# Negative parts of both activations written to the PSUM bank just read, and routing work at other places in the chunks

**Profile.** The page is one execution under the profiler, slowest core; times in us unless marked ns, Lnnn a source line. Parts: engine busy times, 40 slices in busy tenths (PEclk is TensorE's granted clock), DMA queues, the critical chain, the costliest instruction groups (busy, mean ns, idle before and its releaser), DMA issues.

```text
span 1901.1 us, 40865 instructions
## 1 busy us (share of the span) xinstructions
PE 1590.0 (84%) x10341; PEld 858.6 (45%) x10341; DVE 1490.0 (78%) x3641; ACT 1232.2 (65%) x4066; POOL 1056.0 (56%) x1052
## 2 busy tenths in 40 slices
PE   6998898898889889877407999998888888889884
PEld 1344344343334444334304555555555555555553
DVE  3588978888888888888815888897778778878775
ACT  4878877777877877776405777665555555555551
POOL 3116665676666667666773667554445554455452
PEclk9999998898999989987658999999999999999996
DMA  9346975676664756444227777797788888888886
GB/s 239 72 101 150 181 168 155 132 180 135 156 160 130 130 118 154 110 112 119 74 77 229 199 198 196 217 260 239 246 249 252 250 254 251 254 252 256 249 258 237
DMA packets 302206, 351.63 MB, mean 185 GB/s; under 512 B 48452, under 2 KB 252452, under 8 KB 295940
## 3 DMA queue, kind: packets, MB, share of 16 engines
q1 hardware_dynamic: 260644, 264.23, 53.5%
q0 software_dynamic: 41120, 85.81, 14.7%
q10 hardware_dynamic: 320, 0.33, 0.1%
HBM read 179.70 MB, written 180.01 MB: 189 GB/s over the span
## 4 chain that ended last, share of the span: by engine, by line
PE 40%; DVE 17%; issue 15%; POOL 10%; DMA 7%; ACT 5%; SPq 4%; DVEq 1%; POOLq 0%; ACTq 0%
PE bank L821 9%; PE bank L831 8%; POOL pairs_by_group L490 7%; DMA X<-weights_by_group 5%; PE bank L812 5%; PE bank L730 4%; POOL X L484 3%; PE bank L839 3%; PE bank L692 2%; PE bank L789 2%; SPq L546 2%; PE bank L740 2%; PE bank L763 2%; ACT SQR L955 1%; DVE N L1309 1%
## 5 line engine op out<-in xcount | busy, mean ns | idle before, releaser
L521 POOL DMA_INDIRECT results_by_pair<-X,PAIRNO x462 | 463.6, 1003 | 413.1 <-ACT X L980 324.6
L490 POOL DMA_INDIRECT pairs_by_group<-ROWS,idx x400 | 437.9, 1095 | 119.5 <-issue 114.4
L975 ACT ACTIVATE X<-bank,X 128x256 f32<-128x256 f32 x693 | 284.9, 472 | 85.9 <-PE bank L821 77.2
L821 PE MATMUL bank<-X 64*128 64x256 f32 x1848 | 274.9, 417 | 25.1 <-DVE X L1289 18.2
L484 POOL TENSOR_TENSOR X<-Z,X 128x448 f32 (+1 forms) x112 | 139.2, 1243 | 264.8 <-DVE Z L1266 246.8
L831 PE MATMUL bank<-X 128*64 128x256 f32 x1848 | 258.6, 402 | 1.1 <-DVE X L1289 1.1
L812 PE MATMUL bank<-ident,X 128*64 128x128 f32 x1848 | 159.0, 295 | 111.4 <-DMA X<-weights_by_group 110.8
L968 ACT ACTIVATE X<-bank 128x256 f32<-128x256 f32 x231 | 88.8, 384 | 235.2 <-PE bank L812 222.6
L730 PE MATMUL bank<-S,WB 128*128 128x448 bf16 x1008 | 230.9, 377 | 0.0
L821 PEld LDWEIGHTS bank<-X 64*128 64x128 f32 x1848 | 171.4, 194 | 78.8 <-issue 65.3
L1289 DVE TENSOR_SCALAR X<-bank,X 128x256 f32<-128x256 f32 x231 | 110.4, 478 | 112.7 <-PE bank L821 84.8
(11 more groups left out here) (209 smaller groups left out, 2959.9 us busy)
## 6 DMA issues: line engine op xcount, KB each, us to landing
X<-weights_by_group SPq DMA_DIRECT2D x231, 258.5 KB
X<-pairs_by_group SPq DMA_DIRECT2D x231, 134.0 KB
pairs_by_group<-PAD SPq DMA_DIRECT2D x15, 1742.0 KB, 21.2
X<-in_x_dram SPq DMA_DIRECT2D x16, 1568.0 KB, 8.0
block_output<-X SPq DMA_DIRECT2D x112, 224.0 KB, 2.4
ROWS<-block_output SPq DMA_DIRECT2D x16, 1568.0 KB, 14.7
Z<-results_by_pair SPq DMA_DIRECT2D x16, 1568.0 KB, 11.0
out_dram<-ROWS SPq DMA_DIRECT2D x16, 1568.0 KB
```

The costliest lines, as they stand in the source:

```text
L490: pool.indirect_dma_start(rows, bass.IndirectOffsetOnAxis(ap=idx[0:m, p.odd, k:k + 1], axis=0), ROWS[0:m, p.odd, k, :], None).then_inc(s_s ...
L521: pool.indirect_dma_start(done, bass.IndirectOffsetOnAxis(ap=PAIRNO[:, u, j:j + 1], axis=0), RES[:, u, j, :], None,).then_inc(s_back[u], 16)
L821: mm(hidden(q), WR[b, ring, q // 2 * P:(q // 2 + 1) * P], XT[b, ring % 2, :], start=True, stop=True).then_inc(s_h, 1)
L975: last = A(HB[:, ring % 2, q, :], hidden(q), ACT.Relu, bias=WR[:, ring, at:at + 1])
```

**Starting point.**

- median of 3 runs: 1911.46 us (1902.4 to 1915.39)
- the profiled execution: 1903.4 us, span 1901.1 us
- busy in the span: PE 1590.0, VectorE (DVE) 1490.0, ScalarE (ACT) 1232.2, GpSimd (POOL) 1056.0 us
- busy in 350 to 550 us: PE 176.70, DVE 167.14, ACT 152.89, POOL 124.94 us
- granted TensorE clock in 350 to 550 us: 0.91 of full speed
- busy in 1030 to 1901 us: PE 765.61, DVE 701.14, ACT 516.54, POOL 458.56 us

**Reference program.**

```python
x = x + _L0_conv_ref(_ln_c(x), ...)   # x: 32 images, 64 channels, 56 x 56
t = _to_tokens(x)
t = t + _L0_ffn_ref(_ln_t(t), ...)    # 8 experts, one per token, capacity 1.25
x = _from_tokens(t, x)

def rprelu(x, move, slope, bias):
    y = x + c(move)
    y = jnp.where(y > 0, y, c(slope) * y)
    return y + c(bias)

# _L0_conv_ref
out1 = x + move1_bias
out1 = conv(sign(out1), bin_weight(w3), 1, 1)          # 3 x 3
out1 = rprelu(x + bn(out1), prelu1_move, prelu1_slope, prelu1_bias)
out2 = out1 + move2_bias
out2 = conv(sign(out2), bin_weight(w_pw), 1, 0)        # 1 x 1
out2 = rprelu(bn(out2) + out1, prelu2_move, prelu2_slope, prelu2_bias)

# _L0_ffn_ref
idx = argmax(softmax(x @ gate_w + gate_b))             # expert of each token
pos = (cumsum(one_hot) * one_hot).sum(-1) - 1          # its place among that expert's tokens
```

**Change tried.** The negative part goes to columns 0 to 447 of the bank from which VectorE has just read the convolution (CONV for the first activation, PW for the second), and VectorE reads it there. TensorE may therefore write a bank again only when `s_q1` or `s_q2` has been counted, and no longer at `s_z1` or `s_z2`. The pieces of the routing, the scaling of rows, TensorE's totals (L795), prefixes (L771 to L779) and group prefixes (`group_piece`) stand at other places in the chunks, as the diff shows: piece 13, for instance, comes ahead of the second sum of chunk 6, and before it came after the last step of that chunk. The second stage takes its tiles from G1 and G2.

```diff
--- before.py
+++ after.py
@@ -133,9 +133,8 @@
         X2 = sb("X2", [P, TILES * P])
         ROWS = sb("ROWS", [P, 2, TILES, 3 * UNIT])
         SQ = sb("SQ", [P, 2, CW])
-        N1S = sb("N1", [P, 2 * CW])
-        N2S = sb("N2", [P, 2 * CW])
-        N1, N2 = (t[:].rearrange("p (k w) -> p k w", k=2) for t in (N1S, N2S))
+        G1 = sb("gated", [P, 2 * CW])
+        G2 = sb("block_kinds", [1, NSUP])
         S2 = sb("S2", [P, 2, CW], bf16)
         VAR1 = sb("VAR1", [2 * NCH, CW])
         RA1 = sb("RA1", [2 * NCH, CW])
@@ -207,16 +206,16 @@
         HB = part_of(X, P, 2, HC, SUPER)
         WR = part_of(X, P, RING, WCOLS)
         YS = part_of(X, P, 2, SUPER)
-        Y2 = part_of(N1S, P, SUB, P)
-        SGN = part_of(N1S, P, SUB, P)
+        Y2 = part_of(G1, P, SUB, P)
+        SGN = part_of(G1, P, SUB, P)
         PAIRNO = sb("PAIRNO", [P, RING, SUB], u32)
         SPARES = sb("SPARES", [P, RING, SUB])
-        FINITE = part_of(N1S, P, SUB, P).bitcast(i32)
+        FINITE = part_of(G1, P, SUB, P).bitcast(i32)
         RES = part_of(X, P, RING, SUB, WIDE)
         PAD = sb("PAD", [P, 2, UNIT])
         BB = sb("BB", [P, GROUPS, 2 * KT + 1])
         RX = ROWS[:].rearrange("p a k r -> p (a k r)")
-        kinds = part_of(N2S, 1, NSUP)
+        kinds = G2
 
         bank = [ctx.enter_context(nc.psum_tensor(f"bank{n}", [P, 512], fp32)) for n in range(8)]
         CEN, VARP, CONV, PW, SPREAD, PRE = bank[0], bank[1], bank[2:4], bank[4], bank[5], bank[7]
@@ -724,15 +723,13 @@
                         center_chunk(cen, 0, alone)
                     if con:
                         wait(pe, s_s1, con.n * NCH + min(c + 2, NCH))
-                        wait(pe, s_z1, con.n * NCH + c - 1)
+                        wait(pe, s_q1, con.n * NCH + c - 1)
                         for t in range(TAPS):
                             dy, dx = t // 3, t % 3
                             last = mm(CONV[(con.odd + c) % 2][:, 0:CW], WB[:, t, :],
                                       S1[:, con.odd, c * CHUNK_ROWS + dy:(c + 1) * CHUNK_ROWS + dy, dx:dx + W],
                                       start=t == 0, stop=t == TAPS - 1)
                         last.then_inc(s_cv, 1)
-                    if rou and c == 6:
-                        group_piece(rou, 0)
                     if norm:
                         if c == 1:
                             pe.wait_ge(s_r1, norm.n + 1)
@@ -740,8 +737,10 @@
                         mm(SPREAD[:, 0:CW], pick_bc[:, jn, :], RSTD1[:, :], start=True, stop=True).then_inc(s_bc, 1)
                     if late:
                         pe.wait_ge(s_s2, late.n * NCH + j + 1)
-                        wait(pe, s_z2, late.n * NCH + j)
+                        wait(pe, s_q2, late.n * NCH + j)
                         mm(PW[:, 0:CW], WB[:, TAPS, :], S2[:, (late.odd + j) % 2, :], start=True, stop=True).then_inc(s_pw, 1)
+                    if rou and c == 5:
+                        group_piece(rou, 0)
                     if for_rows:
                         for g in range(NG):
                             if group_slot[g] != rows_slot:
@@ -763,7 +762,7 @@
                                 last = mm(ROWP[g][:, at:at + GW], X2[:, k * P:(k + 1) * P],
                                           row_weights[:, :], start=False, stop=k == group_tiles[g][-1])
                             last.then_inc(s_tr, 1)
-                    if rou and c == 5:
+                    if rou and c == 4:
 
                         pe.wait_ge(s_og, rou.n + 1)
                         pe.wait_ge(s_of, rou.n + 1)
@@ -788,14 +787,14 @@
                             wait(pe, s_v1, cen.n)
                         mm(VARP[0:2 * NCH, 0:CW], pick_var[:, c, :], SQ[:, (cen.odd + c) % 2, :],
                            start=c == 0, stop=c == NCH - 1).then_inc(s_vp, 1)
-                    if rou and c == 4:
+                    if rou and c == 3:
 
                         pe.wait_ge(s_oh, rou.n + 1)
                         for e in range(E):
                             last = mm(PRE[0:SLOTS, TOT0 + e:TOT0 + e + 1], onehot[:, :, e], ones[:, 0:1],
                                       start=True, stop=True)
                         last.then_inc(s_tt, 1)
-                    if rou and c == 6:
+                    if rou and c == 5:
                         group_piece(rou, 1)
             software_pipeline(pe, one_pass, s_const)
 
@@ -909,7 +908,7 @@
                         A(RB1[:, :], RA1[:, :], ACT.Square).then_inc(s_nw, 1)
                     if con:
                         wait_apart(act, s_z1, con.n * NCH + c + 1)
-                        A(N1[:, c % 2, :], Z[:, con.z(c * CW)], ACT.Relu, bias=col(NB1P), scale=-1.0).then_inc(s_n1, 1)
+                        A(CONV[(con.odd + c) % 2][:, 0:CW], Z[:, con.z(c * CW)], ACT.Relu, bias=col(NB1P), scale=-1.0).then_inc(s_n1, 1)
                     if norm:
                         wait_apart(act, s_xn, norm.n * NCH + jn + 1)
                         A(S1[:, norm.odd, 1 + jn * CHUNK_ROWS:1 + (jn + 1) * CHUNK_ROWS, 1:1 + W],
@@ -917,7 +916,7 @@
                           bias=prm("move1")).then_inc(s_s1, 1)
                     if late:
                         wait_apart(act, s_z2, late.n * NCH + j + 1)
-                        A(N2[:, j % 2, :], Z[:, late.z(j * CW)], ACT.Relu, bias=col(NB2P),
+                        A(PW[:, 0:CW], Z[:, late.z(j * CW)], ACT.Relu, bias=col(NB2P),
                           scale=-1.0).then_inc(s_n2, 1)
                     if con:
                         wait_apart(act, s_q1, con.n * NCH + c + 1)
@@ -1231,9 +1230,10 @@
                         z = Z[:, norm.z(jn * CW)]
                         V.tensor_tensor(z, z, SPREAD[:, 0:CW], ALU.mult).then_inc(s_xn, 1)
                     if old and c == 0:
-                        route(old, 14)
-                    if rou and c >= 2:
-                        route(rou, {2: 0, 3: 2, 4: 5, 5: 8, 6: 11}[c])
+                        route(old, 15)
+                    if rou:
+                        for piece in {2: (0,), 3: (2, 3), 4: (5, 6, 7), 5: (9,), 6: (13,)}.get(c, ()):
+                            route(rou, piece)
                     if rou and c == 5:
                         scale_rows(rou, 4)
                     if first:
@@ -1247,7 +1247,7 @@
                     if con:
                         dve.wait_ge(s_n1, con.n * NCH + c + 1)
                         z = Z[:, con.z(c * CW)]
-                        V.scalar_tensor_tensor(out=z, in0=N1[:, c % 2, :], scalar=col(OM1), in1=z,
+                        V.scalar_tensor_tensor(out=z, in0=CONV[(con.odd + c) % 2][:, 0:CW], scalar=col(OM1), in1=z,
                                                op0=ALU.mult, op1=ALU.add).then_inc(s_q1, 1)
                     if first:
                         wait(dve, s_nw, nor.n * 2 + 2)
@@ -1255,26 +1255,22 @@
                         V.scalar_tensor_tensor(out=RSTD1[:, :], in0=RB1[:, :], scalar=-3.0, in1=RA1[:, :],
                                                op0=ALU.add, op1=ALU.mult).then_inc(s_r1, 1)
                     if old and c == 0:
-                        route(old, 15)
-                    if rou and c >= 3:
-                        route(rou, {3: 3, 4: 6, 5: 9, 6: 12}[c])
-                    if rou and c == 4:
-                        scale_rows(rou, 1)
+                        route(old, 16)
+                    if rou:
+                        for piece in {3: (4,), 4: (8,), 5: (10, 11, 12), 6: (14,)}.get(c, ()):
+                            route(rou, piece)
+                    if rou and c in (3, 4):
+                        scale_rows(rou, c * 2 - 6)
+                        scale_rows(rou, c * 2 - 5)
                     if late:
                         dve.wait_ge(s_n2, late.n * NCH + j + 1)
                         z = Z[:, late.z(j * CW)]
-                        V.scalar_tensor_tensor(out=z, in0=N2[:, j % 2, :], scalar=col(OMS), in1=z,
+                        V.scalar_tensor_tensor(out=z, in0=PW[:, 0:CW], scalar=col(OMS), in1=z,
                                                op0=ALU.mult, op1=ALU.add).then_inc(s_q2, 1)
-                    if old and c == 0:
-                        route(old, 16)
-                    if rou and c >= 2:
-                        route(rou, {2: 1, 3: 4, 4: 7, 5: 10, 6: 13}[c])
-                    if rou and c in (3, 4):
-                        scale_rows(rou, 0 if c == 3 else 2)
-                    if rou and c == 4:
-                        scale_rows(rou, 3)
+                    if rou and c == 2:
+                        route(rou, 1)
             software_pipeline(dve, one_pass)
-            for c in (14, 15, 16):
+            for c in (15, 16):
                 route(Pair(PAIRS - 1, (PAIRS - 1) % 2), c)
```

**Predicted.** First stage bound by the chain of waits between engines, none of them full. Gains of 2.6 us against losses of 2 us a pass: 0.6 us for 16 pairs, 10 us, from 1911 to 1902 us, between 1870 and 1940.

**After the run.** Slower: a run takes 4.5% more time than it did.

| | before | after |
|---|---|---|
| median | 1902.38 us (1897.2 to 1925.06) | 1989.93 us (1985.15 to 2006.12) |
| ratio of the times | | 1.0449, 95% interval 1.0407 to 1.0491 |
| span of the profiled execution | 1901.1 us | 1988.6 us |
| granted TensorE clock over the span | 0.904 | 0.870 |

The change made the kernel about 87 us slower. All of it is in the first stage: the indices of the first and of the sixteenth pair are written at 154.7 and 958.7 us before, at 157.1 and 1052.0 us after, so the 15 passes between them took (894.9 - 804.0) / 15 = 6.1 us more each. The last 871 us are the second stage in both, with TensorE busy for 766 and 770 us.

The account below looks back on a forecast made before the run.

Parts of the forecast that it names:

- piece 13: VectorE, chunk 6: 3.7 us of routing work now ahead of the second sum, perhaps adding about 2 us a pass.
- the write-back: ScalarE, first stage: negative part written to PSUM; 14 instructions save 1.3 us a pass, perhaps 0.5 us on the chain.
- the price of the moved products: TensorE, first stage: it now meets the pieces it waits for within the same chunk; no size in the main sum.
- its case for the slower side: First stage: ScalarE held 2 us, TensorE waits another 1 us, gains off the chain; 1943 us; slower by over 1%: 0.28.
- The gains: First stage: savings from the write to PSUM and the moved pieces, put at 2.6 us a pass.
- 0.80 us for the totals: VectorE, first stage: its wait for the totals, taken away by computing them a chunk earlier.
- 1.04 us ahead of the normalising step in chunk 6: VectorE, chunk 6: wait of 1.04 us, most of it taken away by moving the group prefix out of that chunk.
- The indices for the scatters: First stage: indices ready about 2 us earlier, letting the scatters start sooner.
- The later release of the banks: TensorE's convolution banks, first stage: costs little, since the second convolution already waits for an older chunk's sign; no size given.

**Why the prediction was wrong.**

The prediction was 1902 us, between 1870 and 1940. From its base of 1911 us that is a ratio of 0.995; measured were 1990 us and a ratio of 1.0449.

1. **The main cause.** TensorE's totals, prefixes and group prefixes for the routing now stand ahead of products that do not need them, in the chunk in which VectorE is only just at the piece that they need. In 800 us TensorE waits 64.0 us for these pieces, where it waited 14.5. The granted clock is at the lower of its two levels (1.2 of 2.4 GHz) for more of the time: its mean in chunk 4 is 0.65 of full speed, where it was 0.73, and in chunk 0 it is 0.68, where it was 0.91. The centring, the variance and the convolution behind run slowly and late, so that VectorE waits for the convolution: 118.2 us in 800 after, 46.1 before. Of the 6.6 us that a pass grew, 3.9 are the same products taking longer. Two comparisons show the part of the clock. With the write-back and only the totals and prefixes moved a chunk earlier, the kernel took 1.012 times the time before; with those prefixes put behind the centring and the variance of the same chunk it took 0.9952, while the wait for their piece hardly changed (10.1 and 7.1 us in 800) and the clock of that chunk rose from 0.69 to 0.88. With extra products that fill the waits of the changed kernel it took 1957.62 us, a ratio of 1.0237, and the clock of chunk 4 rose from 0.65 to 0.89. Of the loss of 4.5%, 1.2% is shown to go with the place of the totals and prefixes and 1.4% with that of piece 13 (3, below); the rest, about 1.8%, came with the other moves and is narrowed down only by exclusion (7).

2. **The step that failed** is the price of the moved products. The prediction wrote that TensorE meets the pieces within the same chunk, but its sum has no term for it; only its case for the slower side gave it a microsecond. It also took each duration as fixed. Measured, the waits of these products alone are about 4.9 us a pass (64.0 us in 13 passes), where they were 1.0, and the same products took 3.9 us a pass longer; other waits of TensorE fell, so that its idle time rose by 2.7 us. On the clock the trace before had already shown the sign: there, too, chunk 4 had a mean clock of 0.73, and in one pass, behind a wait of TensorE of 2.76 us, the convolution took 3.5 us and not 1.9. The Trainium skill, TensorE: Matmul & The Clock Gate, in the section on the clock gate, says that "the default state is throttled, and activity releases the throttle". The run with the extra products agrees, with 0.91 and not 0.84 from 150 to 950 us.

3. **Piece 13 was rightly seen.** This piece, 3.7 us of VectorE's routing work, was moved ahead of the second sum of chunk 6, for which ScalarE waits, and the prediction gave that 2 us a pass. With pieces 13 to 16 put back the kernel took 1.0302 times the time before and a pass 60.07 us, not 62.57: 2.5 us. VectorE's wait for ScalarE at the start of the next pass (39.9 us in 800) went down to 3.0. Part of these 2.5 us is the clock again: that of chunk 0 was 0.68 after, and 0.96 with the pieces put back. How large that part is was not separated.

4. **The gains did not reach the end.** The prediction counted on two waits of VectorE, read from one pass, in every pass: 0.80 us for the totals and 1.04 us ahead of the normalising step in chunk 6. In 12 passes before, the first came in 3 only, 0.2 us a pass on average. The second was there each time, and went from 1.02 to 0.35 us; but what was saved in chunk 6 (9.71 to 7.70 us) came back in chunks 0 and 5. The indices for the scatters, expected about 2 us earlier, were written 9.0 us after the start of the next pass, where it had been 8.3. The write-back was to save 1.3 us a pass on ScalarE, half a microsecond of it on the chain. Written alone it made the negative part 31 ns shorter and not 95 (686 to 655), and the time stayed the same (ratio 0.999, interval 0.9956 to 1.0025). The estimate took the price of an instruction that reads PSUM for one that writes it. The instruction that it took for comparison also reads no bias column (no `cst` in its row), so the 95 ns need not come from PSUM at all; no run here separates the two.

5. **The sums do not come out as written.** The gains that the prediction names are 0.5, 0.80 and at most 1.04 us, some 2.3 us and not 2.6. Its case for the slower side names 2 us for piece 13 and 1 us for TensorE, 3 us a pass, which is 48 us and 1959 us; it wrote some 2 us and 1943. Neither would have reached 1990 us.

6. **The later release of the banks** was rightly called cheap: 11.4 us of waiting in 800 with the write-back alone, and no change in the time. The later last step of the second activation did not cost either: putting it ahead of the pieces again, with pieces 13 to 16 at their old places, gave 1.0398 and not less than 1.0302.

7. **What stays open.** About 1.8% is left between 1.012 and 1.0302. By exclusion it belongs to the group prefixes in chunk 5, or to the pieces of VectorE (8 to 12) and the scaling of rows that moved with them; none was moved alone. And why the clock stays low for longer when the narrow products of the prefixes come first than when the wide ones do was seen, not taken apart: the two kernels differ in that order, and in the little wait for the piece. The changed kernel with all three kinds of products put behind the centring and the variance was not run.

**What to carry to other kernels.**

In a pipeline where each engine runs its list in order, place a product of TensorE by when its operand is ready in the other engine's list, behind the products that do not need it: the same prefixes in the same chunk cost 1.2% ahead of the centring and the variance and nothing behind them. Price a wait of TensorE by the granted clock of the stretch behind it too, since here 3.9 of the 6.6 us that a pass lost were the same work running slower. Read in which chunk the time lies: the average over the stage hides that one chunk gives what another takes. And count a wait over all passes before taking it as a gain: here one of 0.80 us in the pass shown came in 3 passes of 12.

**What the runs showed of the hardware.**

Giving TensorE useless products where it would wait made this kernel faster: with 20 products of 448 columns a pass it took 1.0237 times the time before, and without them 1.0449, a difference of about 40 us. And a ScalarE instruction of 128 x 448 that reads SBUF gained 31 ns by writing PSUM and not SBUF (686 to 655 and 674 to 643 ns), a third of the gap to the one that reads PSUM, writes SBUF and reads no bias column (591 ns). The Trainium skill, ScalarE: Activation LUTs, in the section on what each stage is for, calls PSUM "the lower-latency port" for the destination of an ACTIVATE. The rows agree in direction.
